# Scans over the ends of runs one slot on, dense weights loaded a stage ahead, the diffusion projection unrolled, node sums in one operation

### What is the reference?

```python
def gcn_conv(x, W, b, src, dst, ew, n):          # layer 0, twice
    h = x @ W
    msg = h[src] * (dis[src] * ew * dis[dst])[:, None]
    return segment_sum(msg, dst) + h * (dis * dis)[:, None] + b

def layer1(x):                                   # typed attention
    Q, K, V = (type_matmul(x, W, node_type) for W in (W_Q, W_K, W_V))
    s = sum(Q[dst] * type_matmul(K[src], W_edge, edge_type), -1) / sqrt(128) * mu[edge_type]
    return segment_sum(V[src] * softmax_by_dst(s)[:, None], dst)

def layer2(x):                                   # GCN with self loops
    h = x @ W.T
    return segment_sum(h[src] * norm[:, None], dst) + bias

def layer3(feat):                                # attention, then diffusion
    h = ln(feat)
    fh, ft, fe = (h @ Wh.T, h @ Wt.T, h @ We.T)  # 8 heads of 16
    e = sum(fh[src] * ft[dst] * attn_p, -1) / 16 * log_in_degree[dst]
    a = gated_softmax_by_dst(e, sigmoid(gh[src] + gt[dst]))
    f = fe
    for _ in range(5):
        f = 0.85 * segment_sum(f[src] * a, dst) + 0.15 * fe
    rst = f + feat
    return relu(ln2(rst) @ W1.T + b1) @ W2.T + b2 + rst

h = relu(layernorm(x)); x = x + layer0(h)        # and so on for 1, 2, 3
```

### What does the change do?

In the fused stages the scans over ends move from the end of slots 0 and 2 to slots 1 and 3, behind the multiply of that slot; the use of what was spread back moves behind that slot's reduction; on TensorE the `want` products of a slot now stand before `spread_runs`. The biases of two layers are added to X by one operation at the start of an aggregation stage, and a node stage then forms X + prod * dis block by block in one operation where there were three. The weights of the attention projection and of the feed-forward are loaded in the node stage before. The diffusion projection is unrolled over its 49 blocks, reads its rows without a copy, keeps four output buffers in place of two, and one of its three stores a block is issued by GpSimd.

```diff
-                    if k == 1 and is_chunk(c):
-                        spread_runs(c * 2 + 1, runs_max)
-                    if k == 3 and is_chunk(c):
-                        spread_runs(c * 2 + 2, runs_sum)
                     if is_group(g + 1):
                         n = g + 1
                         pe.wait_ge(spread_ready, n + 1)
@@ -690,6 +689,10 @@
                             ins = nc.tensor.matmul(want[:, (k + 1) % 2, u, 0:width], lhsT=spread[:, (k + 1) % 2, u, :],
                                                    rhs=win[:, (k + 1) % RING, u, :], start=True, stop=True)
                         ins.then_inc(wanted, 1)
+                    if k == 1 and is_chunk(c):
+                        spread_runs(c * 2 + 1, runs_max)
+                    if k == 3 and is_chunk(c):
+                        spread_runs(c * 2 + 2, runs_sum)
...
+                    if here and k == 1:
+                        dve.wait_ge(ends_picked, c * 2 + 1)
+                        V.tensor_tensor_scan(runs_max[:, 1:TURN + 1], max_tiles[:, 0, :], ends[:, 1, :],
+                                             runs_max[:, 0:1], ALU.add, ALU.max)
+                        V.tensor_tensor_scan(runs_max[:, RUN - 1:RUN - 1 + TURN][:, ::-1], max_tiles[:, 1, :][:, ::-1],
+                                             ends[:, 0, :][:, ::-1], -BIG, ALU.add, ALU.max).then_inc(runs_made, 1)
+                    if here and k == 3:
+                        after_link()
+                        dve.wait_ge(ends_picked, c * 2 + 2)
+                        V.tensor_tensor_scan(runs_sum[:, 1:TURN + 1], sum_tiles[:, 0, :], ends[:, 1, :],
+                                             runs_sum[:, 0:1], ALU.mult, ALU.add)
+                        V.tensor_tensor_scan(runs_sum[:, RUN - 1:RUN - 1 + TURN][:, ::-1], sum_tiles[:, 1, :][:, ::-1],
+                                             ends[:, 0, :][:, ::-1], 0.0, ALU.mult, ALU.add).then_inc(runs_made, 1)
                     if gated and is_group(a):
                         dve.wait_ge(weights_copied, T - 1)
                         scale_rows(a, third, k)
...
-                    if here and k == 1:
-                        dve.wait_ge(runs_spread, c * 2 + 1)
-                        for side in range(2):
-                            ins = V.scalar_tensor_tensor(out=back_mine[:, side, :], in0=back[:, side, :], scalar=1.0,
-                                                         in1=of_tile[:, :], op0=ALU.mult, op1=ALU.mult,
-                                                         accum_out=carried[:, side:side + 1])
-                        linked(ins)
...
+                        dve.wait_ge(runs_spread, c * 2 + 1)
+                        for side in range(2):
+                            ins = V.scalar_tensor_tensor(out=back_mine[:, side, :], in0=back[:, side, :], scalar=1.0,
+                                                         in1=of_tile[:, :], op0=ALU.mult, op1=ALU.mult,
+                                                         accum_out=carried[:, side:side + 1])
+                        linked(ins)
...
+            if bias is not None:
+                row = env.rows[:, env.row_names.index(bias), :].unsqueeze(1).to_broadcast([P, NB, F])
+                nc.vector.tensor_tensor(env.X[:, :, :], env.X[:, :, :], row, ALU.add)
...
+            loads = ()
+            if kind == "conv2":
+                WQKV, WE, mu = weights
+                loads = tuple((WQKV[:, :, k * F:(k + 1) * F], env.ins[name].rearrange("t i o -> i t o"))
+                              for k, name in enumerate(("L1_gnn_W_Q", "L1_gnn_W_K", "L1_gnn_W_V"))) + (
+                    (WE[:, :, :], env.ins["L1_gnn_W_edge"].rearrange("t i o -> i t o")),
+                    (mu[:, :], env.ins["L1_gnn_mu"].unsqueeze(0).to_broadcast([P, ETYPES])))
+            if kind == "last":
+                FW1, FW2, fb1 = weights
+                loads = ((FW1[:, :], env.ins["L3_W1T"]), (fb1[:, :], env.ins["L3_b1"]),
+                         (FW2[:, :, :], env.ins["L3_W2T"].rearrange("(c p) o -> p c o", p=P)))
+            for to, given in loads:
+                sp.dma_start(to, given).then_inc(weights_loaded, 16)
...
+                        elif kind in ("conv2", "conv3"):
+                            for b in range(a, z):
+                                ins = V.scalar_tensor_tensor(
+                                    out=x_block(it, b), in0=prod[:, b * P:(b + 1) * P],
+                                    scalar=env.dis[:, bass.ds(it * BG + b, 1), factor:factor + 1].rearrange("p a o -> p (a o)"),
+                                    in1=x_block(it, b), op0=ALU.mult, op1=ALU.add)
+                            link(ins)
                         else:
                             link(V.tensor_tensor(y_half, prod_rows, dis(a, n), ALU.mult))
                         dve.sem_inc(product_taken[half], 1)
                         if kind == "conv1":
                             V.tensor_tensor(y_half, y_half, row("L0_gnn_b1", n), ALU.add).then_inc(y_ready[half], 1)
-                        elif bias is not None:
-                            link(V.tensor_tensor(y_half, y_half, row(env.row_names[bias], n), ALU.add))
-                        if kind in ("conv2", "conv3"):
-                            link(V.tensor_tensor(x_half, x_half, y_half, ALU.add))
...
+            if not att:
+                for n in range(NB + LAG):
+                    step(at(n // 2, n % 2, n))
+                return
...
-                        sp.dma_start(env.FTtab[rows, 0:FG], outc[:, s, 0:FG]).then_inc(stored[s], 16)
-                        sp.dma_start(env.FTtab[rows, FG:FG + F], outc[:, s, 2 * FG:2 * FG + F]).then_inc(stored[s], 16)
-                        sp.dma_start(env.Dtab[rows, :], outc[:, s, FG:2 * FG]).then_inc(stored[s], 16)
+                        d = n % DEPTH
+                        sp.dma_start(env.FTtab[rows, 0:FG], outc[:, d, 0:FG]).then_inc(stored[d], 16)
+                        sp.dma_start(env.FTtab[rows, FG:FG + F], outc[:, d, 2 * FG:2 * FG + F]).then_inc(stored[d], 16)
...
+        if not att:
+            @block.gpsimd
+            def _(pool):
+                for n in range(NB):
+                    d = n % DEPTH
+                    pool.wait_ge(keys_ready, n + 1)
+                    pool.dma_start(env.Dtab[n * P:(n + 1) * P, :], outc[:, d, FG:2 * FG]).then_inc(tails_stored[d], 16)
+                for d in range(DEPTH):
+                    pool.wait_ge(tails_stored[d], 16 * len(range(d, NB, DEPTH)))
...
-                        ins = nc.tensor.transpose(flip[:, s, m * P:(m + 1) * P], masked[:, s, m, :], env.ident[:, :])
+                        block_rows = masked[:, s, m, :] if att else env.den[:, n * P:(n + 1) * P]
+                        ins = nc.tensor.transpose(flip[:, s, m * P:(m + 1) * P], block_rows, env.ident[:, :])
...
-                    else:
-                        nc.vector.tensor_copy(masked[:, s, 0, :], h_block).then_inc(masked_ready, 1)
...
-            for dst_, src_ in ((FW1[:, :], env.ins["L3_W1T"]), (fb1[:, :], env.ins["L3_b1"]),
-                               (FW2[:, :, :], env.ins["L3_W2T"].rearrange("(c p) o -> p c o", p=P))):
-                sp.dma_start(dst_, src_).then_inc(weights_loaded, 16)
...
-        aggregate_phase(nc, env, env.Htab, None, False)
+        aggregate_phase(nc, env, env.Htab, None, False, None, "L2_gnn_bias")
```

More of the change, by code:

```diff
@@ L244, in lone_tile, with aggregate_phase @@
     return LONE_TURN.index(n) if n in LONE_TURN else None
-def aggregate_phase(nc, env, table, scale, clear, flags=None):
+def aggregate_phase(nc, env, table, scale, clear, flags=None, bias=None):
     with ExitStack() as ctx:
@@ L857, in body @@
                         linked(V.tensor_copy(runs_max[:, 0:1], runs_max[:, TURN:TURN + 1]))
[L858 to L864, removed]
                     if is_group(g):
@@ L894, in body @@
                         linked(V.tensor_tensor_scan(total[:, :], sum_flags[:, 0:P], ex[:, :], 0.0, ALU.mult, ALU.add))
+                    if here and k == 3:
+                        dve.wait_ge(runs_spread, c * 2 + 2)
+                        for side in range(2):
+                            ins = V.scalar_tensor_tensor(out=back_mine[:, side, :], in0=back[:, side, :], scalar=1.0,
+                                                         in1=of_tile[:, :], op0=ALU.mult, op1=ALU.mult,
+                                                         accum_out=carried[:, side:side + 1])
+                        linked(ins)
                     if here and k == 3:
@@ L963, in body @@
                     add(b, k, 3)
[L964 to L969, removed]
                     if here and k == 2:
@@ L973, in body @@
                             linked(V.tensor_tensor(part, part, sum_tiles[:, 2, 0:1], ALU.mult))
[L974 to L979, removed]
                     if here and k == 3:
@@ L1338, in close, with node_phase @@
         assert self.n - self.before == self.steps, self.n
```

(79 more changed lines are left out.)

### Where does the old version spend its time?

One profiled execution on the slowest core, in us unless ns is written; L12 is line 12 of the kernel. 1 busy time (PEld: TensorE's weight loads), 2 busy tenths in 40 slices (PEclk: granted clock), 3 DMA queues, 4 the chain that ended last, 5 costly groups with the idle time before them and its releaser, 6 DMA issues. The chain is left out here.

```text
span 10630.0 us, 207432 instructions
## 1 busy us (share of the span) xinstructions
PE 5232.0 (49%) x24370; PEld 4414.0 (42%) x24370; DVE 5739.9 (54%) x17435; ACT 1955.9 (18%) x5224; POOL 7154.1 (67%) x7553
## 2 busy tenths in 40 slices
PE   1444444448677744443677744443444444444445
PEld 1333333335566633332566643333333333333333
DVE  7444544454677743334688864444444444444444
ACT  5000000003677720002566620000000000000002
POOL 6777677760777747772677747776777677767771
PEclk9999955559676755555777755555555555555556
DMA  1222222214666612221666632222222222222221
GB/s 44 56 56 56 56 55 56 56 52 198 183 177 176 177 50 56 56 56 48 166 178 175 177 93 56 56 56 59 56 56 56 59 56 56 56 59 56 56 56 38
DMA packets 819108, 889.13 MB, mean 84 GB/s; under 512 B 297386, under 2 KB 665304, under 8 KB 811450
## 3 DMA queue, kind: packets, MB, share of 16 engines
q0 software_dynamic: 259968, 590.81, 21.5%
q1 hardware_dynamic: 531324, 279.49, 9.5%
q10 hardware_dynamic: 26432, 6.82, 0.3%
HBM read 779.49 MB, written 117.36 MB: 84 GB/s over the span
## 5 line engine op out<-in xcount | busy, mean ns | idle before, releaser
L411 PE MATMUL sums<-onehot,rows 128*128 128x128 f32 x11256 | 2920.4, 440 | 4126.9 <-DVE rows L427 3224.4
L411 PEld LDWEIGHTS sums<-onehot,rows 128*128 128x128 f32 x11256 | 2509.5, 327 | 4538.5 <-DVE rows L427 2068.2
L387 POOL DMA_INDIRECT rows<-Ftab,idx x3216 | 3042.2, 946 | 1024.0 <-issue 948.9
L387 POOL DMA_INDIRECT rows<-Htab,idx x2412 | 2285.8, 948 | 834.9 <-issue 747.4
L506 DVE TENSOR_TENSOR acc<-acc,sums 128x128 f32 x5824 | 1669.5, 287 | 1161.2 <-PE sums L411 553.4
L427 DVE TENSOR_TENSOR rows<-rows,W 128x512 f32<-128x512 f32 x832 | 561.7, 675 | 1719.7 <-DMA rows<-Ftab,idx 1674.9
L654 POOL DMA_INDIRECT big<-Ktab,idx x832 | 790.9, 951 | 558.5 <-DMA idx<-kidx_groups 306.0
L654 POOL DMA_INDIRECT big<-FTtab,idx x832 | 815.4, 980 | 428.6 <-issue 230.2
L84 DVE TENSOR_TENSOR onehot<-iota_near,dloc 128x512 f32<-128x512 f32 x1456 | 993.8, 683 | 0.3
L427 DVE TENSOR_TENSOR rows<-rows,eweight 128x512 f32<-128x512 f32 (+1 forms) x416 | 280.8, 675 | 865.0 <-DMA rows<-Htab,idx 842.4
L705 PE MATMUL sums<-onehot,big 128*128 128x128 f32 x3328 | 682.5, 372 | 113.3 <-ACT big L762 85.9
(11 more groups left out here) (266 smaller groups left out, 5398.1 us busy)
## 6 DMA issues: line engine op xcount, KB each, us to landing
lone<-Ftab ACTq DMA_DIRECT2D x7552, 0.5 KB
lone<-Ftab SPq DMA_DIRECT2D x6784, 0.5 KB
lone<-Htab ACTq DMA_DIRECT2D x5664, 0.5 KB
lone<-Htab SPq DMA_DIRECT2D x5088, 0.5 KB
win<-Dtab SPq DMA_DIRECT2D x832, 68.0 KB
win<-Qtab SPq DMA_DIRECT2D x832, 64.0 KB
rows<-Ftab,idx POOLq DMA_INDIRECT x3216
Ktab<-kv SPq DMA_DIRECT2D x49, 1024.0 KB
```

What stands on the lines that cost most here:

```text
L387: nc.gpsimd.indirect_dma_start(rows[:, k, u, :], None, table, bass.IndirectOffsetOnAxis(ap=idx[:, n % 2, k, u:u + 1], axis=0)).then_inc(fe ...
L411: ins = nc.tensor.matmul(sums[:, k % BANKS, u, :], lhsT=lhsT, rhs=onehot[:, k, u, :], start=True, stop=True)
```

### How fast was the old version?

| | |
|---|---|
| median of 3 runs | 10625.56 us (10622.51 to 10632.63) |
| profiled execution, its own time | 10632.08 us |
| span of its trace | 10630.0 us |
| busy: PE, DVE, ACT, POOL | 5232.0, 5739.9, 1955.9, 7154.1 us |
| first fused stage: POOL's idle time before its gathers | 558.5 us in 832, of them 287.6 us before the first |
| second fused stage: the same | 428.6 us in 832 |
| VectorE idle before the forward scans over ends (L966, L976), both fused stages | 78.4 + 0.9, 74.8 + 48.4 us |
| node stage "conv3", one iteration of seven | 17.6 us |
| diffusion projection, two blocks of 49 (ACT L1866 at 5020.75 and 5024.58 us) | 3.83 us |

### Did it help?

Slower: a run takes 1.3% more time than it did.

The changed kernel takes 10762.2 us (median of 4 runs, 10759.24 to 10766.94) against 10625.4 us before: ratio 1.0128, 95% interval 1.0111 to 1.0146. It is 137 us slower; 67 us faster was forecast, in a range from 10530 to 10592 us.

The account below looks back on a forecast made before the run. The prediction took GpSimd's gathers to set the pace in the fused stages. Gains of 6 us (scans), 32 (node sums), 17 (projection) and 12 (weights) summed to 67 us, giving 10558 us, between 10530 and 10592.

Parts of the forecast that it names:

- GpSimd's pace: Fused stages: GpSimd sets the pace, 951 ns a gather, 20.4 us a turn of 16 in the first; second can't be much shorter.
- mostly slack: First fused stage: the 78 and 75 us VectorE idles before the scans are mostly slack, the ring being three turns deep.
- the strongest way to a slower kernel: Fused stages: four products ahead of each spread, 1.2 us twice a turn beyond GpSimd's slack; about 10690 us; slower 0.03.
- the idle time that the later scans remove: First fused stage: VectorE's idle 78 and 75 us before the scans; removal given 6 us, for fill and drain.
- The node sums: Node stages: fused operations save 2.7 us in 14 iterations on VectorE, less some new waits: 32 us.
- The projection: Diffusion projection: four buffers and a second issuer free store waits, product takes 1.51 us; 0.35 us in 49 blocks, 17 us.
- The weights: Two stage starts: weights loaded ahead save an estimated 12 us.
- The bias sums: Start of aggregation stages: two sums of 128x6272 elements fall where VectorE waits for gathers anyway.
- 61 us forecast: Outside the fused stages: node sums 32 us, projection 17 us and weights 12 us.

### Why was the prediction wrong?

**The cause.** The kernel became slower because in both fused stages TensorE issued the small product that spreads the scanned ends back behind the four window products of its slot. VectorE needs that spread at once. With TensorE's old order put back and all else of the change kept, the kernel took 10555.7 us instead of 10762.2 (by the ratios to the kernel before, 0.9929 instead of 1.0128); with the new order alone put into the kernel before, it took 10912.7 us, and the kernel before took 10633.9 on the same chip. VectorE's idle time before it reads the spread went from 1.2 us to 272 us. It is the products' own time, 1.2 to 2.2 us for four, that delays it: with the waits of the products ahead of the spread but the products behind it, the kernel took 10562.1 us, and with two of the four products ahead 10617.3 us. The Trainium skill says in "PSUM — Partial Sum Buffer", section Engine vs sequencer instructions, that matrix products start and complete in program order. The trace agrees: the spread, whose inputs were there at 5704.8 us, starts at 5707.14, as the fourth window product ends.

**The step that failed.** The prediction treated GpSimd's pace as a floor with room under it: idle time of VectorE in the fused stages was mostly slack, since the ring of gathered rows holds three turns. It took the new order of TensorE's products at nothing in its sum. It did name this very order as the strongest way to a slower kernel, with 1.2 us twice a turn less a slack of one, put it at 10690 us (by these terms, 1.4 us in each of 104 turns on top of 10558, it is 10704), and gave all of "slower" 3 in 100. The step that failed is the slack. Gathers ahead help only against a gather that comes late. They don't help when VectorE's own loop is longer than GpSimd's turn, and that loop had little room. A turn's 16 gathers take GpSimd 20.0 us, at 1.25 us from start to start; the products ahead of two spreads add 2.4 to 4.4 us to VectorE's loop, and the stages can only stay at 20.4 and 20.8 us a turn (1060.8 and 1083.0 us in 52) if the loop has that much to give. The trace of the kernel before shows it: an engine with room behind the one that sets the pace waits for it, and VectorE hardly did. Its waits for a gathered row in the two stages (total, times, longest us), all but 2 us of them in the first 63 us, while the ring fills:

```profile
DVE big L842 <- DMA big<-FTtab,idx: 25.4, 12, 3.6
DVE big L842 <- DMA big<-Ktab,idx: 25.2, 10, 4.9
```

With the spread first again and VectorE's new order kept, the waits for the rows of `Ktab`, in the first stage, are 61.4 us in 33 times: only there has VectorE a little room.

One half of the prediction's reading was right: less idle time for VectorE brings little, since GpSimd is there. The other half doesn't follow from it: more idle time costs in full as soon as VectorE's turn passes GpSimd's. The turns grew to 22.1 and 22.7 us, 1.7 and 1.9 us more, where the prediction's way to a slower kernel had 1.4. Of the 186 us of stage time, 145 are VectorE's idle time at the scans and reads. Its busy time rose by 22 us (1667 to 1689 us in the two stages), and 19 us are in its other waits, which partly grew (40.9 us instead of 8.6 for the copied scores in the first stage) and partly shrank.

**The sign was to be had.** The timeline of the kernel before shows VectorE reading the spread 0.6 us after TensorE made it (5717.44 and 5718.04 us), with no idle time, and the window products starting 1.3 us after it was made. A step that puts 1.2 to 2.2 us of work in front of a result that is read 0.6 us after it is made delays the reader by the difference, less what the reader does in between. The later read covers one reduction, 0.67 us, and in the second stage a gate of 0.17 us as well.

**What VectorE's new order brought.** The prediction gave 6 us for the idle time that the later scans remove. With TensorE's order as before, the kernel took 10555.7 us with VectorE's new order against 10568.8 without it, 13 us; in the traces the first stage falls from 1060.4 to 1049.7 us and the second doesn't (1079.9 and 1080.6). GpSimd's 832 gathers at 951 ns and 0.30 us between them are 1041 us, so little is left to gain there. The idle time before the scans fell from 202.5 to 90.8 us there, and only 10 to 13 us of that is seen: this part of the reasoning held.

**The node sums.** 32 us were forecast for one operation a block in place of three, 2.7 us in each of 14 iterations less some waits. An iteration of the third convolution's node stage fell from 17.6 to 15.3 us, one of the second's from 10.2 to 7.9 us: 2.3 us in 14 is 32 us. Right.

**The projection.** 17 us were forecast, 0.35 us a block, since TensorE's product at the lower clock seemed to bound it. It fell from 1.89 us a block to 1.05 us (90.9 and 50.4 us from the first to the last copy), 41 us. This term was mis-sized: it rests on one product of 1.51 us at the lower clock, and that was not the usual case. Of the 49 blocks before, 30 had the product in 0.8 to 0.9 us, and of those after, 45; the granted clock of the projection was 0.83 before and 0.95 after.

**The weights and the biases.** 12 us were forecast for the weights. About 5 us show before the attention projection: from the first moments of the node stage to the first masked block it is 59.0 us instead of 80.2, and 16 of these 21 us are the node sums. The feed-forward's first output comes 2.7 us sooner after its first row, but the whole stretch from the last gather of the second fused stage to the end is 2.2 us longer: 2.5 us more pass between that gather and the node stage behind it, 1.2 us more in the node stage that now loads the weights. The bias sums were said to be hidden; they cost 9 us, as the last section shows. The errors outside the fused stages nearly cancel, and that is luck: 61 us forecast, 58 us in the traces, 65 us by the medians with the whole fused stage as before. The parts above add up to more, about 70 us. Of the difference 3.9 us stand between the projection's last product and the first gather behind it (14.5 us instead of 10.6), and 4.5 us between the last gathers of the fused stages and the node stages behind them; the rest was not traced.

### What carries over to other kernels?

On an engine that works in program order, ask of every moved instruction who waits for it and how soon. A small product that another engine reads at once goes ahead of long ones; the long ones stood behind it here at no cost that shows. And an engine that sets the pace gives slack to the others only as far as their own loop is shorter: compare the turns, not the shares, and look whether the other engine ever waits for the one that sets the pace, before an idle time is called free in both directions.

### What was not expected of the hardware?

The bias sum, 6272 elements a partition on VectorE from SBUF to SBUF, held up a gather that GpSimd started beside it. Timeline of the changed kernel at the start of the first aggregation stage:

```profile
257.57 6.69 DVE L487 TENSOR_TENSOR X<-X,rows_b 128x6272 f32<-128x6272 f32 x1
...
260.82 4.49 POOL L387 DMA_INDIRECT rows<-Htab,idx  x1 [58.37 <-issue]
...
265.61 0.95 POOL L387 DMA_INDIRECT rows<-Htab,idx  x1 [0.30 <-issue]
```

And at the other stage with such a sum:

```profile
3922.55 6.68 DVE L487 TENSOR_TENSOR X<-X,rows_b 128x6272 f32<-128x6272 f32 x1
...
3923.40 6.69 POOL L387 DMA_INDIRECT rows<-Htab,idx  x1 [26.15 <-DMA idx<-in_src_turns]
```

The first gather took 4.49 and 6.69 us in place of 1.17 and 0.97, and ended 1.05 and 0.85 us after the sum did. It is the same in the five other runs with the sum (4.2 to 4.5 and 6.6 to 6.7 us). Since GpSimd sets the pace there, the 3.3 and 5.7 us aren't made up, 9 us that the prediction had called hidden: the first copy behind the first of these stages comes at 1278.1 us instead of 1273.9, and only 0.4 us of that was there at the stage's start; the second takes 1008.9 us from first to last gather instead of 1002.8. The Trainium skill says in "SBUF — State Buffer", section Who interferes with whom, that a VectorE instruction with two SBUF inputs contends with a GpSimd instruction that reads SBUF, and that the port pair the two share is an exclusive lock. This gather reads its indices from SBUF, and the trace agrees: both gathers end about a gather's usual length after the sum. No run here tried the sum with one of its inputs elsewhere.

The granted clock of the second fused stage was 0.74 before, 0.70 in the changed kernel, 0.65 with TensorE's order alone, and 0.75 with it put back; with two of the products ahead, where VectorE waits too, it was 0.76. At the lower of its two levels (1.2 GHz) four window products take 2.2 us in this stage and at the higher (2.4 GHz) 1.2. Over the stage, four took 1.62 us in the mean before and 1.78 in the changed kernel, so a part of the loss may be the products' own slower pace. What lowered the clock, and how much of the loss is due to it, was not separated.
